# Output product of 16 late expert tiles in three float32r products of split operands, and Wkv's first load in two parts

## What was changed

W2 is split by slices of 512 columns into a high part, rounded to float32r, and a low part, the difference: ScalarE copies slices 0 to 3 to the high part, GpSimd slices 4 to 15, VectorE subtracts all 16. Of the 18 late tiles the first two keep the float32 output product; for the other 16 VectorE splits the activations hT in the same way, and TensorE adds high x high, high x low and low x high in one PSUM bank. The split operands lie over memory whose earlier content is done with by then (the values v, the rows, the queries, the end of the region); some small tiles move out of v for it. At the start Wkv's load of 128 rows x 1024 columns is issued as two halves, the first products wait for each load by itself, and three warming matmuls take the place of six. The third and fourth chunk of W2 are loaded once the first two have landed.

```diff
+        def beneath(name, skip, n):
+            with nc.sbuf_tensor(name + "_skip", [P, max(skip, 1)], F32):
+                if skip:
+                    with nc.sbuf_tensor(name, [P, n], F32R) as t:
+                        return t
+            with nc.sbuf_tensor(name, [P, n], F32R) as t:
+                return t
+        w2_low = [beneath(f"w2_low{c}", c * E * C, E * C)[:, :] for c in range(HID // P)]
+        assert NT * ROW >= HID // P * E * C
         rows = sb("rows", [P, NT, ROW])
...
+        assert E * C == 2048 and H * QB == 2 * E * C 
+        w2_high3 = beneath("w2_high3", 0, E * C)
         q_now = sb("q_now", [P, H, QB], F16)
...
         kT = sb("kT", [P, PAIRS, 2, KT * P], F16)
+        w2_high = [beneath(f"w2_high{c}", c * E * C, E * C)[:, :] for c in range(HID // P - 1)] + [w2_high3[:, :]]
         v = sb("v", [P, KT, INNER])
         REGION_COLS = 10752
+        hT_low = [beneath(f"hT_low{i}", REGION_COLS - (4 - i) * HID, HID)[:, :] for i in range(2)]
+        hT_high = [beneath(f"hT_high{i}", REGION_COLS - (2 - i) * HID, HID)[:, :] for i in range(2)]
         region = sb("region", [P, REGION_COLS])
...
+        SLICE = 512
+        W2_SLICES = HC * W2_COLS // SLICE
+        PLAIN, ACT_SLICES = 2, 4
+        def w2_slice(of, n):
+            c, at = divmod(n * SLICE, W2_COLS)
+            return of[c][:, at:at + SLICE]
+        high_split, low_split, w2_high_ready, w2_low_ready, w2_high_kept = (
+            sem(n) for n in ("high_split", "low_split", "w2_high_ready", "w2_low_ready", "w2_high_kept"))
         full_cmp = sb("full_cmp", [P, E, FULL_BEFORE])
...
             sp.wait_ge(scores_ready, NQB * STEPS)
+            sp.wait_ge(in_w2, 16 * 2)
             for c in range(2, HC):
...
+            def keep_w2_high(first, end):
+                for n in range(first, end):
+                    pool.tensor_copy(w2_slice(w2_high, n), w2_slice(w2, n)).then_inc(w2_high_ready, 1)
             for it in range(NQB):
+                if it == NQB - 1:
+                    pool.wait_ge(pv_done, NQB * STEPS + NP)
+                    pool.wait_ge(in_w2, 16 * 2)
+                    keep_w2_high(ACT_SLICES, 8)
+                    pool.wait_ge(in_w2, 16 * HC)
+                    keep_w2_high(8, 10)
...
                     pool.tensor_tensor(xt, xt, yt[:, j, :], ALU.add).then_inc(x1_ready, 1)
+                if it == NQB - 1:
+                    keep_w2_high(10, 12)
                 pool.wait_ge(ep2_stats, it + 1)
...
                 link(last)
+                if it == NQB - 1:
+                    keep_w2_high(12, W2_SLICES)
                 pool.wait_ge(routed, it + 1)
...
-            act.dma_start(wkv1, Wkv[0:P, :]).then_inc(in_wkv1, 16)
+            act.dma_start(wkv1[:, 0:INNER], Wkv[0:P, 0:INNER]).then_inc(in_wkv1, 16)
+            act.dma_start(wkv1[:, INNER:2 * INNER], Wkv[0:P, INNER:2 * INNER]).then_inc(in_wkv1v, 16)
             act.dma_start(wkv2[0:C2, :], Wkv[P:CC, 0:INNER]).then_inc(in_wkv2k, 16)
...
             act.wait_ge(in_w1, 16 * CH)
+            act.wait_ge(in_w2, 16 * 2)
+            act.wait_ge(pv_done, NQB * STEPS + NP)
+            for n in range(ACT_SLICES):
+                act.activation(w2_slice(w2_high, n), w2_slice(w2, n), ACT.Copy).then_inc(w2_high_kept, 1)
             act.wait_ge(pv_done, NQB * STEPS + NP - UNSUMMED)
...
                     for half, out in enumerate(outs):
+                        if n == 0:
+                            pe.wait_ge(in_wkv1v if half == 1 else in_wkv1, 16)
                         if half == 1 and n >= 1:
...
                         pe.matmul(out, chunk1T[b], wkv1[:, half * INNER:(half + 1) * INNER], start=True, stop=False)
+                    if n == 0:
+                        pe.wait_ge(in_wkv2k, 16)
+                        pe.wait_ge(in_wkv2v, 16)
                     for half, out in enumerate(outs):
...
-                    keep_warm(6, ident[:, :], pairbank[1][:, 0:P])
-                    for load in (in_wkv1, in_wkv2k, in_wkv2v):
-                        pe.wait_ge(load, 16)
+                    keep_warm(3, ident[:, :], pairbank[1][:, 0:P])
                 if s == KT:
...
             keep_warm(4, both_pairs, pairbank[1][:, 0:INNER])
-            def ffn_step(j, b, n2):
+            def output_in_parts(j, b):
+                e = pe.value_load(owner[0:1, bass.ds(j, 1)], min_val=0, max_val=E - 1)
+                pe.wait_ge(fin_ready, j + 1)
+                for m in range(HC):
+                    pe.wait_ge(high_split, j * 2 - 2 * (FIRST + PLAIN) + (m // 2 + 1))
+                    for w in (w2_high, w2_low):
+                        pe.matmul(output_bank(b), hT_high[b % 2][:, m * P:(m + 1) * P], w[m][:, bass.ds(e * C, C)],
+                                  start=(m == 0 and w is w2_high), stop=False)
+                for m in range(HC):
+                    pe.wait_ge(low_split, j * 2 - 2 * (FIRST + PLAIN) + (m // 2 + 1))
+                    last = pe.matmul(output_bank(b), hT_low[b % 2][:, m * P:(m + 1) * P],
+                                     w2_high[m][:, bass.ds(e * C, C)], start=False, stop=(m == HC - 1))
+                last.then_inc(o_ready, 1)
+            def ffn_step(j, b, n2, output_of):
...
                     turn_xs(j + 2, (b + 2) % XB, n2)
-                output(j, b)
+                output_of(j, b)
...
             turn_xs(FIRST + 1, 0, 1)
-            with pe.Fori(0, LATE // XB - 1) as i:
+            for j in range(FIRST, FIRST + PLAIN):
+                ffn_step(j, j % XB, (j + 2) // XB, output)
+            pe.wait_ge(w2_low_ready, W2_SLICES)
+            for j in range(FIRST + PLAIN, FIRST + XB):
+                ffn_step(j, j % XB, (j + 2) // XB, output_in_parts)
+            with pe.Fori(1, LATE // XB - 1) as i:
                 for b in range(FIRST, FIRST + XB):
-                    ffn_step(i * XB + b, b % XB, i + (b + 2) // XB)
+                    ffn_step(i * XB + b, b % XB, i + (b + 2) // XB, output_in_parts)
             for j in range(SLOT_TILES - XB, SLOT_TILES):
-                ffn_step(j, j % XB, (j + 2) // XB if j + 2 < SLOT_TILES else None)
+                ffn_step(j, j % XB, (j + 2) // XB if j + 2 < SLOT_TILES else None, output_in_parts)
...
+            dve.wait_ge(scattered, 16 * NT)
+            def keep_w2_low(first, end):
+                for n in range(first, end):
+                    if n < ACT_SLICES:
+                        dve.wait_ge(w2_high_kept, n + 1)
+                    else:
+                        dve.wait_ge(w2_high_ready, n + 1 - ACT_SLICES)
+                    dve.tensor_tensor(w2_slice(w2_low, n), w2_slice(w2, n), w2_slice(w2_high, n).bitcast(F32),
+                                      ALU.subtract).then_inc(w2_low_ready, 1)
+            def split_hT(j, b):
+                for half in range(2):
+                    c = slice(half * HID // 2, (half + 1) * HID // 2)
+                    dve.wait_ge(hT_ready, j * HC + (2 * HC + 2 * half + 2))
+                    dve.tensor_copy(hT_high[b % 2][:, c], hT[b % 2][:, c]).then_inc(high_split, 1)
+                for half in range(2):
+                    c = slice(half * HID // 2, (half + 1) * HID // 2)
+                    dve.wait_ge(high_split, j * 2 - 2 * (FIRST + PLAIN) + (half + 1))
+                    dve.tensor_tensor(hT_low[b % 2][:, c], hT[b % 2][:, c], hT_high[b % 2][:, c].bitcast(F32),
+                                      ALU.subtract).then_inc(low_split, 1)
+            keep_w2_low(0, 5)
             copy_xsT(FIRST, FIRST)
+            keep_w2_low(5, 9)
             copy_xsT(FIRST + 1, FIRST + 1)
+            keep_w2_low(9, 12)
+            copy_xsT(FIRST + 2, FIRST)
+            keep_w2_low(12, W2_SLICES)
+            finish(FIRST, FIRST)
+            copy_xsT(FIRST + 3, FIRST + 1)
             def ffn_step(j, b):
-                if not isinstance(j, int) or j + 2 < SLOT_TILES:
+                if not isinstance(j, int) or (FIRST + 3 < j + 2 < SLOT_TILES):
                     copy_xsT(j + 2, b)
+                if not isinstance(j, int) or j + 1 < SLOT_TILES:
+                    split_hT(j + 1, b + 1)
                 finish(j, b % XB)
-            with dve.Fori(0, LATE // XB - 1) as i:
+            for j in range(FIRST + 1, FIRST + XB):
+                ffn_step(j, j)
+            with dve.Fori(1, LATE // XB - 1) as i:
                 for b in range(FIRST, FIRST + XB):
```

More of the change, by code:

```diff
@@ L12 @@
 F16 = mybir.dt.float16
+F32R = mybir.dt.float32r
 I32 = mybir.dt.int32
@@ L227, in flamingo_block @@
         slot_i = sb("slot_i", [P, NT], U32)
-        vflat = v[:, :, :].rearrange("p a b -> p (a b)")
-        tiles_cmp = vflat[:, 0:E * NT].rearrange("p (e t) -> p e t", e=E)
+        tiles_cmp = sb("tiles_cmp", [P, E, NT])[:, :, :]
         expert_count, tiles_of, tiles_end, tiles_start, row_shift = (
[L231 to L234, removed]
+            sb(n, [P, E])[:, :] for n in ("expert_count", "tiles_of", "tiles_end", "tiles_start", "row_shift"))
```

(9 more changed lines are left out.)

## The program it belongs to

```python
kv = jnp.einsum('bmd,de->bme', context, Wkv)           # 1601 x 192 by 192 x 1024
k, v = jnp.split(kv, 2, axis=-1)
...
idx = jnp.argmax(gates, axis=1)                        # expert of each of 2048 tokens
h = jnp.einsum('nc,ech->neh', x, W1) + b1[None]        # C = 256 -> H = 512
h = jax.nn.gelu(take(h, idx), approximate=False)
o = jnp.einsum('nh,ehc->nec', h, W2) + b2[None]        # H = 512 -> C = 256
o = take(o, idx) * scores[:, None]
```

## Baseline

| what | value |
| --- | --- |
| median of 3 runs | 615.68 us (615.48 to 616.94) |
| the profiled execution's own time | 615.84 us |
| its span | 614.1 us |
| granted TensorE clock, mean | 0.997 |
| busy: PE, DVE, ACT, POOL | 96%, 74%, 59%, 25% |
| busy from 560 to 570 us, of 10 us: PE, DVE, ACT, POOL | 10.00, 3.73, 6.25, 2.50 us |
| VectorE per late tile: copy of tokens, add of b2, gate and residual | 425, 425 and 485 ns |
| ScalarE per late tile: four gelus of 368 ns, two W1 copies | 634 and 621 ns |

### Profiler output for the unedited kernel

How to read it: one execution, slowest core, us unless ns; L and a number is a source line. 1 busy time by engine, 2 the same in 40 slices (tenths; PEclk the granted TensorE clock), 3 DMA queues, 4 the chain that set the end, 5 groups by cost and what they waited for, 6 DMA issues and landing times.

```text
span 614.1 us, 10417 instructions
## 1 busy us (share of the span) xinstructions
PE 587.1 (96%) x3372; PEld 274.6 (45%) x3373; DVE 457.3 (74%) x712; ACT 361.0 (59%) x483; POOL 155.9 (25%) x189
## 2 busy tenths in 40 slices
PE   5899998999999999999999999999999999999995
PEld 3344553333333532342352234244324358679995
DVE  2797996878888769878967996986888876723332
ACT  1345666767666476766637775655676537346651
POOL 1756884000000034103007200201610202512222
PEclk9999999999999999999999999999999999999998
DMA  8800999999400000002300000400000190242320
GB/s 257 300 2 1 360 376 376 376 375 377 167 1 18 0 19 19 1 17 88 136 17 0 17 17 0 155 0 0 0 0 0 51 305 4 102 133 84 103 82 17
DMA packets 37785, 66.82 MB, mean 109 GB/s; under 512 B 3093, under 2 KB 11510, under 8 KB 37624
## 3 DMA queue, kind: packets, MB, share of 16 engines
q1 hardware_dynamic: 32990, 57.76, 27.3%
q0 software_dynamic: 2384, 6.31, 2.8%
q10 hardware_dynamic: 2378, 2.34, 1.4%
HBM read 20.89 MB, written 43.28 MB: 104 GB/s over the span
## 4 chain that ended last, share of the span: by engine, by line
PE 68%; DVE 14%; POOL 6%; issue 5%; ACT 3%; DMA 2%; DVEq 0%; ACTq 0%; POOLq 0%; SPq 0%
PE bank L841 23%; PE pairbank L827 17%; PE bank L1031 7%; PE pairbank L1041 5%; PE bank L859 4%; DVE region L1259 3%; DVE region L1254 3%; POOL region L524 3%; PE pairbank L785 2%; PE pairbank L786 2%; POOL rows L527 2%; ACT region L606 2%; PE bank L798 1%; DMA region<-in_L_xattn_Wkv 1%; PE bank L852 1%
## 5 line engine op out<-in xcount | busy, mean ns | idle before, releaser
L606 ACT ACTIVATE region<-pairbank,key_bias,sim_scale 128x1024 f32<-128x1024 f32 (+1 forms) x208 | 241.7, 1202 | 139.4 <-PE pairbank L827 123.4
L1254 DVE TENSOR_TENSOR region<-region 128x1024 f32<-128x1024 f32 (+1 forms) x174 | 217.4, 1250 | 34.0 <-ACT region L606 28.1
L841 PE MATMUL bank<-region,v 128*64 128x512 f32 (+1 forms) x832 | 201.9, 605 | 1.5 <-ACT region L606 1.4
L827 PE MATMUL pairbank<-q_now,kT 64*128 64x512 f16 (+1 forms) x1248 | 154.8, 378 | 4.8 <-ACT region L606 4.5
L827 PEld LDWEIGHTS pairbank<-q_now,kT 64*128 64x128 f16 (+1 forms) x1248 | 51.9, 95 | 126.6 <-ACT region L606 60.4
L841 PEld LDWEIGHTS bank<-region,v 128*64 128x64 f32 (+1 forms) x832 | 50.3, 136 | 105.0 <-issue 99.6
L520 POOL TENSOR_TENSOR st_w<-st_w,minus_half 128x4 f32<-128x4 f32 x4 | 4.1, 1034 | 205.5 <-DVE st_w L1294 205.5
L1259 DVE RECIPROCAL region<-bank 128x512 f32<-128x512 f32 x15 | 50.3, 3350 | 0.0
L501 POOL TENSOR_TENSOR inv_norm<-norm_sq,minus_half 128x8 f32<-128x8 f32 x29 | 48.6, 1676 | 2.5 <-POOL norm_sq L498 0.2
L689 ACT ACTIVATE region<-bank,b1t 128x128 f32<-128x128 f32 x92 | 26.3, 370 | 35.6 <-PE bank L1031 35.6
L1031 PE MATMUL bank<-region 128*128 128x128 f32 x368 | 45.3, 276 | 1.5 <-issue 0.9
(11 more groups left out here) (235 smaller groups left out, 621.8 us busy)
## 6 DMA issues: line engine op xcount, KB each, us to landing
tokens_by_expert<-empty_rows SPq DMA_DIRECT2D x8, 4369.0 KB, 33.7
region<-tokens_by_expert SPq DMA_DIRECT2D x18, 257.0 KB, 2.7
q_now<-q_later SPq DMA_DIRECT2D x12, 256.0 KB, 2.2
rows<-in_x SPq DMA_DIRECT2D x4, 512.0 KB, 10.5
w_first<-in_L_ffn_W SPq DMA_DIRECT2D x1, 2048.0 KB, 15.1
q_later<-in_L_ffn_W SPq DMA_DIRECT2D x1, 2048.0 KB, 7.7
kT<-in_L_ffn_W SPq DMA_DIRECT2D x2, 1024.0 KB, 7.1
region<-tokens_by_expert ACTq DMA_DIRECT2D x5, 257.0 KB, 3.2
```

Of the source, the lines that this page charges most:

```text
L606: act.activation(probs[k % NP][0:r, :], pairbank[k % 2][0:r, :], ACT.Exp, bias=key_bias[0:r, kt:kt + 1], scale=sim_scale[0:r, :]).then_inc ...
L827: last = pe.matmul(pairbank[k % 2][0:r, i * QB:(i + 1) * QB], kT[channels, pair, of_key, kt * P:kt * P + r], q_now[channels, 2 * pair + of ...
L841: last = pe.matmul(bank[pair % 2][i * D:(i + 1) * D, :], v[0:r, kt, h * D:(h + 1) * D], probs[k % NP][0:r, i * QB:(i + 1) * QB], start=(kt ...
L1254: dve.tensor_tensor(acc[0:r, :], acc[0:r, :], probs[k % NP][0:r, :], ALU.add).then_inc(psum_added, 1)
```

## Timing with the edit

Run time stayed within half a per cent, down by 0.44%.

The changed kernel took 614.09 us by the median of 8 runs (612.24 to 614.68), the kernel before 616.10 us in the same comparison: ratio 0.9956, 95% interval 0.9944 to 0.9969, so 1.9 to 3.5 us faster (the two medians alone differ by 2.0 us). The forecast was 610.3 us, 5.4 us faster, and its range ended at 613.5. Two of the eight executions took 612.24 and 612.85 us at a mean granted clock of 0.996, the other six 613.74 to 614.68 us at 0.993 to 0.995; the profiled one is the 612.85 us one, so the traces differ by more (span 614.1 to 611.1 us) than the medians.

The account below looks back on a forecast made before the run. From 550 us on TensorE was taken to set the pace. Output products 5.6, less 0.6 for VectorE's chain, less 0.3 for splitting W2, plus 0.7 at the start, gave 5.4 us saved: 610.3 us, range 606.0 to 613.5.

Parts of the forecast that it names:

- A float32r column costs what a float16 column does, and the weight load hides behind it: 1.4 us for twelve.: Output products of the late tiles: twelve float32r instructions take about 1.4 us, 0.35 us less per tile, 5.6 us over 16.
- VectorE has four passes more per tile and stays just under TensorE, with 0.6 us taken off for the tight chain.: Late tiles: VectorE's four added half-tile passes, about 0.3 us each, fit under a 3.4 us tile, but tightly; 0.6 us off.
- GpSimd is mostly idle, so its part of splitting W2 costs nothing, and the whole split about 0.3 us.: Splitting W2 before the late tiles: mostly hidden in idle time; VectorE's remaining subtractions may push the first ones by 0.3 us.
- Starting the first projection on the half of Wkv that lands first gives 0.7 us.: Kernel start: TensorE waits 0.40 us for Wkv; starting a first product on the half landing first gains about 0.7 us.

## Looking back

### Why the prediction was wrong

The kernel became faster because three float32r products over split operands take TensorE 1.42 us per tile where the float32 product took 1.73 us, in a stretch in which TensorE works without a gap: 3.42 us per late tile instead of 3.73 us, 4.9 us over 16 tiles. With the float32 product put back and all splitting kept, the kernel took 618.45 us against 616.40 us before, in a side-by-side comparison. By the two traces about 2 us of the 4.9 us is given back elsewhere, and that is where the forecast of 5.4 us failed, above all with GpSimd's part of splitting W2 and at the end of the kernel.

- *A float32r column costs what a float16 column does, and the weight load hides behind it: 1.4 us for twelve.* Right: 1.42 us, 0.118 us per instruction of 256 columns. The sum did not follow from it, though: six pairs of 512 float16 columns in 1.47 us give 1.44 to 1.47 us for twelve instructions, so 0.26 to 0.29 us less per tile and 4.2 to 4.6 us over 16 tiles. The sum took 0.35 us and 5.6 us; measured are 0.31 us and 4.9 us.
- *VectorE has four passes more per tile and stays just under TensorE, with 0.6 us taken off for the tight chain.* VectorE's load was right (38.74 of 50 us; the casts average 0.34 us, the subtractions 0.42 us), but the deduction was not needed: TensorE has no wait in these tiles. By luck it made up for the 5.6 us that were too much; the two terms together gave 5.0 us, measured 4.9 us.
- *GpSimd is mostly idle, so its part of splitting W2 costs nothing, and the whole split about 0.3 us.* This is the step that failed: it asked only whether GpSimd had time. Its four casts of 0.58 us ran from 494.98 us beside the small VectorE operations that route the tokens, on which TensorE waits, and three of them, of 0.17 to 0.25 us, took 0.52 to 0.68 us: the chain to the reciprocal behind them took 3.71 us in place of 2.58 us, and 1.13 us was lost. With those four casts started later, and nothing else changed, the chain fell to 2.57 us; with ScalarE's copies moved out of the stretch instead it stayed at 3.70 us. The Trainium skill, "SBUF — State Buffer", section "Who interferes with whom", says that VectorE and GpSimd share one pair of SBUF ports, which one instruction holds to its end, that tensor_tensor with both inputs in SBUF and the faster modes of tensor_scalar want it, that tensor_reduce never does, and that ScalarE waits on nobody. The trace agrees: the comparison and the subtraction (tensor_tensor) and the minimum (tensor_scalar) were stretched, the reduction between them stayed at 0.25 us, and ScalarE's four copies took 2.17 us beside GpSimd's casts and 2.17 us without them; in which mode the minimum ran, no row shows. The subtractions on VectorE, for which the 0.3 us was meant, cost next to nothing: the stage up to tile 7 grew by 0.10 us, although five of them, at 0.62 us each, are 3.1 us and not quite the 2.97 us that they were to fit into.
- *Starting the first projection on the half of Wkv that lands first gives 0.7 us.* The 0.7 us was not worked out, and its size is not settled. Between the two traces the start gave 0.31 us: TensorE was done with its first projection 1.56 us earlier, but VectorE's first sum of squares, which all that follows hangs on, waited behind small loads of key scales and mask and started only 0.23 us earlier, at 13.79 instead of 14.02 us. In four other runs with the same start it began between 13.12 and 13.66 us, and where it began at 13.12 us the attention ended 1.01 us earlier than in the one trace of the kernel before. So 0.7 us lies within what single executions show, and that this term was too high is not shown. With the mask read one step later, VectorE took 1.77 us in place of 2.77 us from the key scales to the first sum, but the key scales landed 0.78 us later in that run; what the mask costs in time stays open.
- *The end of the kernel.* The sum had no term for it, and it cost 0.94 us: after the last tile's hidden product there is no other one under which its gelu, two casts and two subtractions could be done, and the finish of the tile before stood behind them on VectorE. About 0.2 us of it is the last cast, which took 0.51 us in place of 0.29 us while GpSimd sent an earlier tile; that the send stretched it is likely, but no run took the send away alone. With the last tile left in float32 and unsplit, 0.66 us of it came back.

5.4 us forecast, less 0.9 us (W2's split, 1.23 instead of 0.3 us), less 0.4 us (start, in this one pair of traces), less 0.9 us (end), less 0.1 us (tiles), is 3.1 us; the two traces differ by 3.0 us. The medians differ by 2.0 us, and the interval of the ratio allows 1.9 to 3.5 us. The changed kernel's trace is of one of its two fastest executions; falls of the clock, told in the last section, may be what made the other six slower, but that is not shown.

### What to carry to other kernels

An engine that is idle is not yet free: before GpSimd is given copies, look at which VectorE operations run beside them. Here it was operations of one or two SBUF operands (tensor_tensor, tensor_scalar) that were stretched; reciprocals and products that read PSUM kept their 1.75 and 0.42 us beside the same casts, so that is where the copies belonged. An extra pass that hides in the steady state of a pipeline comes into the open at its last step, so price the last tile by itself, or leave it on the old path. And when one engine is to start earlier, look for the first wait of the engine behind it: its in-order queue may be held by a small load that has nothing to do with the work.

### What the runs showed of the hardware that was not expected

After a wait of TensorE of about 2 us the granted clock fell to half in some executions. These are windows of the run in which VectorE read the mask one step later (us of busy time of each engine, then the granted clock, the DMA share and GB/s):

```profile
core 0: us, PE busy (x) PEld busy (x) DVE busy (x) ACT busy (x) POOL busy (x), PEclk, DMA share, GB/s
498.00:500.00 2.00, 0.74 (x4) 0.31 (x2) 1.93 (x6) 0.50 (x1) 0.00 (x0) 1.00 1.11 435
500.00:502.00 2.00, 1.24 (x5) 1.14 (x6) 1.97 (x3) 0.65 (x2) 1.17 (x2) 0.94 0.83 285
502.00:504.00 2.00, 2.00 (x6) 1.53 (x6) 0.80 (x2) 0.00 (x0) 0.00 (x0) 0.50 0.81 239
504.00:506.00 2.00, 2.00 (x8) 1.62 (x7) 1.35 (x3) 0.00 (x0) 0.00 (x0) 0.71 0.88 248
506.00:508.00 2.00, 2.00 (x11) 1.76 (x10) 0.00 (x0) 0.00 (x0) 0.00 (x0) 1.00 0.55 161
```

TensorE waited for VectorE from 498.7 to 500.8 us, then worked at 0.50 of the clock (1.2 instead of 2.4 GHz) until about 505 us. From the first comparison of the routing chain to the first float32r output product it took 59.64 us here. With the float32 products put back the clock fell at the same place (0.50 from 502 to 504 us), after a wait of 2.03 us, and the same stage took 59.65 us. Three traces have the same wait of 2.02 to 2.03 us there and kept 1.00: the changed kernel's own and those with ScalarE's copies moved or the last tile left in float32; their stage took 57.95 to 58.13 us. So the same wait costs 1.5 to 1.7 us in one execution and nothing in another.

Three traces fell in the attention, at 448, 246 and 348 us, behind two waits of 0.94 to 0.95 us and 0.44 us close together, and there the time from VectorE's first sum to the first comparison was 482.73 to 482.76 us in place of 481.20 to 481.31 us: again 1.5 us. The kernel before has the same two waits at these places, and its trace kept 1.00.

The 2 us wait is twice as long as before (0.89 us) because of GpSimd's casts: with these moved it was 0.88 us. That the longer wait makes such falls more frequent, and that this is why six of eight executions of the changed kernel were slower than the profiled one, was only argued. The clock fell at that place in two of the five traces with the long wait and in neither of the two with the short one, which is little to go by. Against it stands that with the mask read later, and the same long wait, six of ten executions took 611.41 to 612.06 us, less than the fastest of the changed kernel. The mean clock does not decide it: it was 0.996 in the changed kernel's trace, which has no fall, and 0.996 in three traces with one.

VectorE's cast of half of hT takes 0.29 us as a rule, and about 0.50 us in some tiles, in the changed kernel's trace always when it starts 0.58 to 0.60 us into a send of GpSimd (0.97 us); casts that start 0.06 to 0.44 us or 0.90 us into a send keep their 0.29 or 0.30 us. Why only these are stretched is not shown. In the tiles before the last it costs nothing, since TensorE sets the pace; in the last tile it stands in the chain of waits.
